# Shared experts in pairs of units: gate and up products of 512 columns every second slot

### What does this kernel compute?

```python
# flat: 2048 x 512, the normed tokens; combine: the weights of the 4 experts of each token
g = jnp.einsum('nd,edf->enf', flat, Wg)          # 64 experts, F = 128
u = jnp.einsum('nd,edf->enf', flat, Wu)
hw = jax.nn.silu(g) * u * combine.T[:, :, None]
out = jnp.einsum('enf,efd->nd', hw, Wd)
for i in range(2):                               # shared experts, hidden size 512 each
    sh = jax.nn.silu(flat @ Sg[i]) * (flat @ Su[i])
    out = out + sh @ Sd[i]
return x + attention(xn) + out
```

### What does the change do?

The shared experts' units are taken in pairs, once in every second slot (odd `f`). `wshared` is laid out anew, so that the gate and up columns of two units stand together: one product gives 256 gate and 256 up columns, a full PSUM bank. Silu, product with up, and the copies of the hidden values become 256 columns wide, once in two slots. The shared hidden values of a pair are transposed, and go through both their down products, in the next slot (even `f`). The split of the next tile of tokens moves from the 8th slot to the one after it.

```diff
+NQ = NS // 2
+PAIRS = NT * NQ
-            h_r = sb("h_r", [P, 2, 2, P], F32R, middle)
+            h_r = [sb(f"h_r{k}", [P, 2, (k + 1) * P], F32R, middle) for k in range(2)]
...
 # ScalarE
                 silu(0, s)
-                if f:
-                    hidden_high(1, s - 1)
+                if f and f % 2 == 0:
+                    hidden_high(1, pair_of(f, i))
                 if more:
                     tokens_high(s + 1, f + 1)
...
-                silu(1, s)
+                if f % 2:
+                    silu(1, pair_of(f, i))
                 hidden_high(0, s)
-                if f == NS - 1 and more:
+                if f == NS:
                     tile_high(i + 1)
...
 # TensorE
-            def up(kind, s, lhs, w):
+            def up(kind, s, lhs, weights):
                 at_least(pe, h_ok[kind], s)
                 for d in range(DC):
-                    mm = in_parts(psum[:, 1 + kind, 0:2 * F], [lhs[:, a, d, :] for a in range(2)],
-                                  [gate_up(w[:, b], d) for b in range(2)], d == 0, d == DC - 1)
+                    mm = in_parts(psum[:, 1 + kind, 0:(kind + 1) * 2 * F], [lhs[:, a, d, :] for a in range(2)],
+                                  [weights(b, d) for b in range(2)], d == 0, d == DC - 1)
...
+            def down_shared(q, f, tile):
+                pe.wait_ge(hT_low[1], q + 1)
+                m = (f - 1) // 2
+                if m == 0:
                     at_least(pe, sh_read, tile)
+                for n in range(2):
+                    mm = in_parts(psum[:, 7, :], [h_r[1][:, a, n * P:(n + 1) * P] for a in range(2)],
+                                  [shared_columns(m, b, DC * 4 * F + n * D, D) for b in range(2)], m == 0 and n == 0, m == NQ - 1 and n == 1)
+                mm.then_inc(sh_ps, 1)
...
-                up(0, s, xT_r[:, f % 2], ew_r[f % 2])
+                up(0, s, xT_r[:, f % 2], lambda b, d: gate_up(ew_r[f % 2][:, b], d))
+                second = f and f % 2 == 0
+                if second:
+                    transpose_hidden(1, pair_of(f, i))
                 if f:
                     down_expert(s - 1, f - 1)
-                    transpose_hidden(1, s - 1)
-                u = f % NS
-                tile = i if f < NS else i + 1
                 if not isinstance(s, int) or s + 1 < SLOTS:
                     transpose_tokens(s + 1, f + 1)
-                if u == 0:
-                    pe.wait_ge(st_low, tile + 1)
-                if isinstance(s, int) and s < NS:
-                    pe.wait_ge(sw_low, s + 1)
-                up(1, s, xst_r, sw_r[:, u])
-                if f:
-                    down_shared(s - 1, f - 1, i)
+                if f == 1:
+                    pe.wait_ge(st_low, i + 1)
+                if f % 2:
+                    if isinstance(s, int) and s < NS:
+                        pe.wait_ge(sw_low, s + 1)
+                    up(1, pair_of(f, i), xst_r, lambda b, d: shared_columns((f - 1) // 2, b, d * 4 * F, 4 * F))
+                if second:
+                    down_shared(pair_of(f, i), f, i)
                 transpose_hidden(0, s)
...
 # VectorE
                 hidden(0, s, f)
-                if f:
-                    hidden_low(1, s - 1)
+                if f and f % 2 == 0:
+                    hidden_low(1, pair_of(f, i))
                 if more:
                     tokens_low(s + 1, f + 1)
                     routing_share(s + 1, f + 1)
                     expert_low(s + 1, f + 1, DOWN, edn_high, edn_low)
-                hidden(1, s, f)
+                if f % 2:
+                    hidden(1, pair_of(f, i), f)
                 hidden_low(0, s)
```

More of the change, by code:

```diff
@@ L219, in build @@
             sraw.append(sb("sraw1", [P, WCOLS], phase=middle))
-            h_r = sb("h_r", [P, 2, 2, P], F32R, middle)
-            hb = sb("hb", [P, 2, F], phase=middle)
-            sg = sb("sg", [P, 2, F], phase=middle)
+            h_r = [sb(f"h_r{k}", [P, 2, (k + 1) * P], F32R, middle) for k in range(2)]
+            hb = [sb(f"hb{k}", [P, (k + 1) * F], phase=middle) for k in range(2)]
+            sg = [sb(f"sg{k}", [P, (k + 1) * F], phase=middle) for k in range(2)]
             ysb = sb("ysb", [P, 2, D], phase=middle)
@@ L242, in gate_up, with pair_of, shared_columns @@
             return w[:, c * 2 * F:(c + 1) * 2 * F]
+        def pair_of(f, i):
+            return i * NQ + (f - 1) // 2
+        def shared_columns(m, b, first, width):
+            half, first = first // WCOLS, first % WCOLS
+            return sw_r[:, 2 * m + half, b, first:first + width]
         def down(w):
@@ L465, in _ @@
             sp.wait_ge(y_out[1], 16 * SLOTS // 2)
-            sp.wait_ge(sh_ps, SLOTS)
+            sp.wait_ge(sh_ps, PAIRS)
             for c in chunks:
@@ L727, in tile_high @@
                 act.wait_ge(xtile_in, i * 16 + 16)
-                at_least(act, gu_ps[1], i * NS)
+                at_least(act, gu_ps[1], i * NQ)
                 act.activation(xst_r[:, 0], xtile[:, :, :], ACT.Copy).then_inc(st_high, 1)
@@ L733, in silu @@
                 at_least(act, h_ok[kind], s)
-                act.activation(sg[:, kind], psum[:, 1 + kind, 0:F], ACT.Silu).then_inc(silu_ok[kind], 1)
+                act.activation(sg[kind][:, :], psum[:, 1 + kind, 0:(kind + 1) * F], ACT.Silu).then_inc(silu_ok[kind], 1)
             def hidden_high(kind, s):
@@ L738, in hidden_high @@
                 at_least(act, y_ps if kind == 0 else sh_ps, s)
-                act.activation(h_r[:, kind, 0], psum[:, 3 + kind, 0:P], ACT.Copy).then_inc(hT_high[kind], 1)
+                act.activation(h_r[kind][:, 0], psum[:, 3 + kind, 0:(kind + 1) * P], ACT.Copy).then_inc(hT_high[kind], 1)
             def rows_out(y, f):
@@ L780, in _ @@
             act.activation(td[:, 0:1], td[:, 9:10], ACT.Exp)
-            hidden_high(1, SLOTS - 1)
+            hidden_high(1, PAIRS - 1)
             rows_out(SLOTS - 1, SLOTS - 1)
@@ L789, in _ @@
             act.wait_ge(gu_ps[0], SLOTS)
-            act.wait_ge(gu_ps[1], SLOTS)
+            act.wait_ge(gu_ps[1], PAIRS)
             act.wait_ge(x_low, SLOTS)
@@ L825, in part @@
                             act.wait_ge(part_out, 16 * NT)
-                            act.wait_ge(sh_ps, SLOTS)
+                            act.wait_ge(sh_ps, PAIRS)
                     if n == VALUES_STEPS[1]:
@@ L973, in transpose_hidden @@
                 at_least(pe, hT_low[kind], s)
-                pe.transpose(psum[:, 3 + kind, 0:P], hb[:, kind, :], ident[:, :]).then_inc(hT_ps[kind], 1)
+                for n in range(kind + 1):
+                    mm = pe.transpose(psum[:, 3 + kind, n * P:(n + 1) * P], hb[kind][:, n * F:(n + 1) * F], ident[:, :])
+                mm.then_inc(hT_ps[kind], 1)
             def down_expert(y, f):
@@ L980, in down_expert @@
                 w = ew_r[f % 2]
-                in_parts(psum[:, 5 + f % 2, :], [h_r[:, 0, a, :] for a in range(2)], [down(w[:, b]) for b in range(2)],
+                in_parts(psum[:, 5 + f % 2, :], [h_r[0][:, a, :] for a in range(2)], [down(w[:, b]) for b in range(2)],
                          True, True).then_inc(y_ps, 1)
-            def down_shared(y, f, tile):
-                pe.wait_ge(hT_low[1], y + 1)
-                u = f % NS
-                if u == 0:
+            def down_shared(q, f, tile):
+                pe.wait_ge(hT_low[1], q + 1)
+                m = (f - 1) // 2
+                if m == 0:
                     at_least(pe, sh_read, tile)
-                in_parts(psum[:, 7, :], [h_r[:, 1, a, :] for a in range(2)], [down(sw_r[:, u, b]) for b in range(2)],
-                         u == 0, u == NS - 1).then_inc(sh_ps, 1)
+                for n in range(2):
+                    mm = in_parts(psum[:, 7, :], [h_r[1][:, a, n * P:(n + 1) * P] for a in range(2)],
+                                  [shared_columns(m, b, DC * 4 * F + n * D, D) for b in range(2)], m == 0 and n == 0, m == NQ - 1 and n == 1)
+                mm.then_inc(sh_ps, 1)
             pe.wait_ge(eidrow_ok, 1)
@@ L1019, in _ @@
             down_expert(SLOTS - 1, SLOTS - 1)
-            transpose_hidden(1, SLOTS - 1)
-            down_shared(SLOTS - 1, SLOTS - 1, NT - 1)
+            transpose_hidden(1, PAIRS - 1)
+            down_shared(PAIRS - 1, NS, NT - 1)
             pe.wait_ge(x_low, SLOTS)
             pe.wait_ge(h_ok[0], SLOTS)
-            pe.wait_ge(h_ok[1], SLOTS)
+            pe.wait_ge(h_ok[1], PAIRS)
             pe.wait_ge(hT_low[0], SLOTS)
-            pe.wait_ge(hT_low[1], SLOTS)
+            pe.wait_ge(hT_low[1], PAIRS)
             pe.wait_ge(y_ok, SLOTS)
@@ L1304, in hidden @@
                     dve.wait_ge(share_ok, s + 1)
-                    dve.scalar_tensor_tensor(hb[:, kind], psum[:, 1 + kind, F:2 * F], share[:, f % 2:f % 2 + 1], sg[:, kind],
+                    dve.scalar_tensor_tensor(hb[0][:, :], psum[:, 1, F:2 * F], share[:, f % 2:f % 2 + 1], sg[0][:, :],
                                              ALU.mult, ALU.mult).then_inc(h_ok[kind], 1)
```

(18 more changed lines are left out.)

### What did one profiled run look like?

How to read it: one execution, slowest core, us unless ns; L and a number is a source line. 1 busy time by engine, 2 the same in 40 slices (tenths; PEclk the granted TensorE clock), 3 DMA queues, 4 the chain that set the end, 5 groups by cost and what they waited for, 6 DMA issues and landing times.

```text
span 1177.9 us, 23215 instructions
## 1 busy us (share of the span) xinstructions
PE 1099.0 (93%) x7034; PEld 894.2 (76%) x7034; DVE 902.6 (77%) x1744; ACT 884.6 (75%) x1575; POOL 427.7 (36%) x413
## 2 busy tenths in 40 slices
PE   7897799379999999999999999999998999999998
PEld 5675578267999999999999999999984555555555
DVE  6455898358888788878887888788865877887877
ACT  3584598457777777777777777777767999999997
POOL 3000788743333333333333333333314888700000
PEclk9988899779999999999999999999998999999999
DMA  7731161368888888888888888988869999921301
GB/s 290 250 108 37 38 215 54 125 190 327 295 292 276 311 292 297 271 312 299 287 278 308 298 279 286 310 291 291 280 197 260 160 149 138 164 53 46 130 6 36
DMA packets 99630, 251.07 MB, mean 213 GB/s; under 512 B 13680, under 2 KB 34416, under 8 KB 99200
## 3 DMA queue, kind: packets, MB, share of 16 engines
q1 hardware_dynamic: 78048, 195.84, 48.6%
q0 software_dynamic: 21536, 54.64, 19.5%
HBM read 191.03 MB, written 59.41 MB: 213 GB/s over the span
## 4 chain that ended last, share of the span: by engine, by line
PE 68%; ACT 6%; issue 3%; DVE 2%; DMA 1%; POOL 0%; ACTq 0%; POOLq 0%; DVEq 0%
PE psum L849 56%; PE psum L961 5%; PE psum L1046 4%; ACT ph L817 3%; PE psum L974 2%; ACT pf L815 2%; DMA sraw<-wshared 1%; PE psum L1049 0%; DVE sw_r L1281 0%; PE psum L1072 0%; ACT osb L805 0%; DVE pl L1390 0%; ACT v_r L795 0%; DVE acc L1380 0%; DMA xg<-xn_dram,idx_now 0%
## 5 line engine op out<-in xcount | busy, mean ns | idle before, releaser
L1276 DVE TENSOR_TENSOR ew_r<-eraw,ew_r 128x1024 fp32r<-128x1024 f32 (+1 forms) x256 | 245.0, 957 | 76.1 <-ACT ew_r L710 65.1
L849 PE MATMUL psum<-ph,v_r 128*65 128x512 f32 (+3 forms) x640 | 218.3, 390 | 0.4
L710 ACT ACTIVATE ew_r<-eraw 128x1024 fp32r<-128x1024 f32 (+1 forms) x256 | 215.6, 843 | 2.8 <-issue 2.8
L849 PE MATMUL psum<-ew_r,xT_r 128*128 128x256 f32 x1536 | 215.9, 290 | 1.5 <-issue 1.5
L849 PE MATMUL psum<-sw_r,xst_r 128*128 128x256 f32 x1536 | 216.3, 291 | 0.5
L1390 DVE TENSOR_TENSOR pl<-pf,ph 128x1024 fp32r<-128x1024 f32 (+1 forms) x160 | 176.1, 1117 | 52.3 <-ACT ph L817 49.4
L849 PEld LDWEIGHTS psum<-ew_r,xT_r 128*128 128x128 f32 x1536 | 192.3, 191 | 13.5 <-issue 1.9
L849 PEld LDWEIGHTS psum<-sw_r,xst_r 128*128 128x128 f32 x1536 | 193.0, 192 | 1.9 <-DVE sw_r L1281 1.8
L528 POOL COPY idx_now<-table 128x1 uint32 (+1 forms) x128 | 73.2, 572 | 313.8 <-DVE chosen L1297 312.0
L530 POOL DMA_INDIRECT xg<-xn_dram,idx_now x128 | 136.2, 1064 | 101.5 <-POOL idx_now L528 95.7
L815 ACT ACTIVATE pf<-psum 128x1024 f32<-128x1024 f32 (+1 forms) x160 | 154.2, 979 | 14.5 <-PE psum L1046 13.8
(11 more groups left out here) (164 smaller groups left out, 1675.8 us busy)
## 6 DMA issues: line engine op xcount, KB each, us to landing
eraw<-wexperts SPq DMA_DIRECT2D x128, 768.0 KB, 6.9
y_dram<-ysb SPq DMA_DIRECT2D x128, 256.0 KB, 5.3
sraw<-wshared SPq DMA_DIRECT2D x8, 768.0 KB, 7.4
v_dram<-vals SPq DMA_DIRECT2D x4, 1040.0 KB, 4.9
vraw<-v_dram SPq DMA_DIRECT2D x8, 520.0 KB, 7.5
reg_b<-x SPq DMA_DIRECT2D x4, 1024.0 KB, 9.4
xn_dram<-reg_b SPq DMA_DIRECT2D x4, 1024.0 KB, 5.9
xT_dram<-xnT SPq DMA_DIRECT2D x16, 256.0 KB, 3.9
```

Of the source, the lines that this page charges most:

```text
L710: act.activation(ew_r[f % 2][:, 0, cols], eraw[:, f % 4, cols], ACT.Copy).then_inc(done, 1)
L849: mm = pe.matmul(dst, lhs[a], rhs[b], start=first and n == 0, stop=last and n == 2)
L1276: dve.tensor_tensor(ew_r[f % 2][:, 1, cols], eraw[:, f % 4, cols], as_f32(ew_r[f % 2][:, 0, cols]), ALU.subtract).then_inc(done, 1)
```

### How fast was the old version?

| | before |
|---|---|
| time, median of 3 runs | 1174.96 us (1174.15 to 1175.87) |
| time of the profiled execution | 1179.96 us |
| its span | 1177.9 us |
| TensorE busy, products | 1099.0 us (93%) |
| VectorE busy | 902.6 us (77%) |
| ScalarE busy | 884.6 us (75%) |
| GpSimd busy | 427.7 us (36%) |
| DMA, mean over the span | 213 GB/s |

### What was expected?

Inside the slots TensorE was taken as the bound; an even slot of about 5.0 us and an odd one of about 5.2 made a pair 10.2 us, 0.4 longer, some 25 us over 64 pairs: 1199 us, between 1172 and 1214.

### Did it help?

New time over old: 1.0453, so slower.

The changed kernel takes 1227.57 us (median of 5 runs, 1225.3 to 1229.42), the kernel before 1174.15 us (5 runs): a ratio of 1.0453, 95% interval 1.0434 to 1.0471, or 53 us slower. The forecast was 1199 us.

What follows compares the result with a forecast made beforehand.

Steps and rivals of the forecast that it cites:

- The chain: In even slots, shared down products wait on ScalarE and VectorE, starting at about 3.7 us; TensorE would reach them at 2.8.
- the time of TensorE's products of 512 columns: In a pair's wide product, twelve of 512 columns take about 2.6 us, 215 ns each, replacing 24 of 256 at 3.04 us.
- the gain that the prediction gave TensorE alone: Were TensorE alone the limit, a pair would go from 9.84 to about 9.4 us, 64 pairs giving back some 29 us.
- The strongest way to the other side: ScalarE and VectorE queues overlap more or run ahead over odd slots, TensorE barely waits, ending near 1150 us; faster had 0.19.

### Why was the prediction right in direction and wrong in size?

**Main cause.** The change made the kernel 53 us slower (1174.15 to 1227.57 us) because TensorE now waits in every even slot for about 0.78 us before the shared down products. They need the transposed hidden values of the pair, which pass a chain over ScalarE and VectorE; before, those values were made while TensorE did the shared gate and up product, with 0.97 us to spare. With the down products reading the values of the pair before, all else left in place (which leaves out that a tile's sums are those of its own pairs), the kernel took 1189.5 us, 38 us less. The wait of 0.78 us over 64 pairs would be 50 us; the rest did not come back because a shorter wait, for the residual of the tokens, came up in its place (a residual is the low part of an operand, a subtraction by VectorE). With this order alone put into the kernel before (each shared down product ahead of the shared gate and up product, single units and 256 columns kept), it took 1281.0 us. A second wait of TensorE, 0.47 us at the edge of each tile, makes up most of the rest: with the low part of the next tile's tokens made ahead of two additions the changed kernel took 1218.4 us, and with both edits 1180.26 us.

**The chain: right.** The prediction followed the queue on the other engines from the end of the wide product (the gate and up product of a pair, 512 columns): ScalarE's silu of the pair ahead of its copy of the routed hidden values, ScalarE's split of 1024 routed weight columns, 1.05 us, VectorE's 1.44 us from there to the shared residual, and that residual at 256 columns. It put the start of the shared down products at 3.7 us into the even slot; it came at 3.60 (609.33 to 612.93). TensorE would have reached them at 2.8, as forecast. By the trace the split begins at 0.64 us, not at 0.7 to 0.8, and ends at 1.70 (611.03); the residual begins 1.43 us later (612.46) and takes 0.41.

**The step that failed: the time of TensorE's products of 512 columns.** The prediction took the twelve of the wide product at about 2.6 us, an estimate of 215 ns each, somewhat under what it read as an upper bound: 233 ns, from three such products, start to start. They took 2.84 us, 237 ns each, so 233 was no bound but about the pace itself. The same error sits in both slots. The odd one takes 5.43 us (603.90 to 609.33), not 5.2; in the even one the six shared down products took 1.52 us (602.38 to 603.90), not 1.3, and as they started 0.1 us sooner than forecast it takes 5.12 us, not 5.0. That is 0.35 us a pair, 22 us over 64 pairs. It also undoes the gain that the prediction gave TensorE alone, a pair of about 9.4 us after 9.84, some 29 us in all. The wide product gains 0.20 us a pair by the trace, and with it in 256 columns again the kernel took 1233.2 us, only 6 us more; the down products of the even slot take about as much longer (0.79 us for the three routed ones after 0.70, 1.52 for the six shared ones after 1.40). Without its wait a pair would take 9.77 us. Why the down products take longer there was not tried. The Trainium skill, TensorE: Matmul & The Clock Gate, section Back-to-back issue gap, gives 518 cycles for a product of 512 columns and 262 for one of 256, 216 and 109 ns at 2.4 GHz; this trace, each product with its own weight load, shows 237 and 127 ns, and the measurement decides. The same section of the Trainium skill says that with weight loads between the products both operations set the pace, and this trace, with both spacings above the plain ones, is in line with it; the 131 ns that it names for 512 columns is not what this kernel shows.

**A step that was missing: the edge of the tile.** The prediction did not price the split of the next tile's tokens that moved behind the additions of the last slot. It costs 0.47 us of TensorE's time at the start of the next tile's first pair; doing it first gave back 9 us, of which 15 times 0.47 us explain 7.

**The sum.** The forecast had a pair of 10.2 us after 9.84, which is 0.36 us, or 23 us over 64 pairs (it rounded them to 0.4 and 25). With 22 for products of 512 columns and 9 for the edges that makes 54; 53 were measured.

**The strongest way to the other side** had the queues overlap, TensorE barely wait and the kernel end near 1150 us. They did not overlap that far, and with both waits removed it ended at 1180.26 us. Two things hold it there: TensorE's own work for a pair is only about 0.1 us shorter than before, and the even slot, 4.44 us in that run, holds the wait of the next routed product for the residual of the tokens (it starts 0.18 us behind the transpose ahead of it, where 0.02 or 0.03 us is usual). Together a pair takes 9.90 us after 9.84. With that wait gone too, an estimate from 64 times some 0.16 us is 10 us less, near 1170 us: a little under the kernel before, and far from 1150. No run shows it.

### What carries over to other kernels?

When a product is moved, ask what its time was hiding: here the shared gate and up product stood between the transpose of the hidden values and their down product, and taking it out of every second slot laid bare a chain over two engines that no busy share showed. Merging products of 256 into 512 columns saved only 10 to 17 ns for each product of 512 here, so read the spacing of both widths from the trace, from start to start and without an optimistic rounding, before counting on it. Work at the edge of a loop that is moved behind other work of its engine needs its own place in the sum.

### What did the runs show of the hardware?

- The spacing of TensorE's products at a granted clock of 1.00, each with its own weight load: 127 ns for 256 columns (1.52 us for twelve, in the kernel before), 237 ns for 512 (2.84 us for twelve, in the changed one). Two of 256 thus cost only 17 ns more than one of 512; with the pair's product done as 24 of 256 columns in a row they took 123 ns each (2.96 us), and the difference shrinks to 10 ns.
- A busy share can hide a wait. TensorE's fell only from 93% to 91% though the kernel lost 53 us, and where its products started 0.78 us late the record shows only 0.53 us idle, since the ends of the products ahead are modelled. The gap between starts is the safer reading.
- ScalarE's copies and VectorE's residuals of 256 columns took 384 and 415 ns where those of 128 columns took 275 and 287 ns, so one wide operation costs less than two narrow ones. That brought no time back in this kernel: what counted was when the chain through both engines ended, and not how much they did.
